# Audio-tower layer on eight cores: the first batch's token projection on split fp32r halves, with the opening's loads, readout row and warm-up rearranged

## The chip, the cores and the metric

The kernel runs on the 8 cores of one Trainium2 chip. Each core takes 4 of the 32 batches and all of the weights; no core talks to another. The metric is the device time of the slowest core in microseconds (us). The engines of a core are TensorE (PE, with its weight loads as PEld), VectorE (DVE), ScalarE (ACT), GpSimd (POOL) and SyncE (SP, which here only issues transfers).

## The reference, cut to what matters

```python
def tok(X, W, b):                                  # X: [batch, 256, 256], first row is the readout
    proj = other @ W[:d] + readout @ W[d:] + b     # 255 token rows; one readout row added to all
    return gelu(proj, approximate=False)
def attn(x):                                       # 16 heads of 64
    q, k, v = split(x @ qkv_w.T)
    return softmax(q @ k.T * scale + bias[rel_buckets]) @ v @ o_w.T
def ffn(x):                                        # int32 weights, dequantised by 1/127
    return (silu(x @ wg.T) * (x @ wu.T)) @ wd.T
h = tok(x, W, b)
h = h + attn(layernorm(h))
h = h + ffn(layernorm(h))
```

All inputs and outputs are float32.

## The kernel before

The program is written by hand, one instruction list for each engine. Each engine carries out its list strictly in order, and semaphores join the lists. No scheduler is at work: the order in the text is the order on the chip.

TensorE multiplies in two ways. A plain float32 matmul (written "fp32" here) shows as two records in the trace. A matmul on fp32r tiles shows as one. To keep float32 accuracy with fp32r, an operand is cut into a high half (its value rounded to fp32r) and a low half (the rest), and `split_mm` sums three products: high by high, high by low, low by high. ACT makes the high halves of the weights (`piece_high`), DVE the low ones (`piece_low`). For the integer FFN weights POOL makes the high halves (`integer_high`).

The opening, before the regular steps begin: PE runs 8 warm-up matmuls, forms the readout row (`readouts`: readout by w2, plus b), and computes the bias table (the matmul of `emb_sb` and `hot_sb`, signalled by `rel_mm`). `tokens(batch)` is the token projection of one batch: for each of two tiles, two fp32 matmuls with w1 and a third that adds the readout row. ACT follows with GELU, DVE and POOL with the layer norm, PE transposes the result (`norm_transposed`) and computes the queries and keys of head pair 0 (`queries_keys(0, 0)`).

After that, `step` runs for G = 0 to 35, one head pair per G, 8 to a batch. Scores of pair G, the transposes of the probabilities of pair G-1 (`probs_transposed`), the product with the values of G-2 (`values_probs`) and the output projection of G-3 (`project`) follow each other, with FFN work of the batch before between them. In step G = 1 the transposes stand ahead of the scores.

The bias table takes a way round through DRAM: DVE copies it to `moved` (`rel_out`), ACT issues a transfer to `bias_rows` (`rel_stored`), and SP then loads eight windows of it (`load_bias(g)`, 384 KB each). SP issues all loads from one list. `load_weights(j)` loads, for j = 0 to 9: 0 and 1 the queries' and keys' weights of heads 0 to 7, 2 the values' of these heads (wv), 3 and 4 queries and keys of heads 8 to 15, 5 their values, 6 wo, 7 wg, 8 wu, 9 wd. The wait for `rel_stored` stands in the middle of that list.

POOL's list has one place that matters here. `integer_high(16)` and `(17)`, which need wg (load 7), stand ahead of all steps. `INT_HI_AT = {0: (18,), 1: (19,), ...}` puts `integer_high(18)`, which needs wu (load 8), at the end of step 0, and thus ahead of `normalise_probs` of pair 0, the first instruction of step 1. PE's first transposes wait for the latter (`prob_done`):

```python
for n in INT_HI_EARLY:          # (16, 17): wg
    integer_high(n)
...
if pair(G - 1):
    normalise_probs(*pair(G - 1))
...
for n in INT_HI_AT.get(G, ()):  # at G = 0: 18, from wu
    integer_high(n)
```

Of the kernel before, what the change touches and what calls it, by code (L numbers as in the profile page):

```python
# [46 lines left out]
WINDOW = T + P  # L47

# [25 lines left out]
def tower_kernel(nc, x_cols, readout, tok_w, tok_b, emb, one_hot, w_qk, w_v, w_o, w_gate, w_up,  # L74
# [4 lines left out]
    with ctx:  # L79
# [48 lines left out]
        with ExitStack() as early:  # L128
            w1 = sb("w1", [P, KD, D], F32, early)
            w2 = sb("w2", [P, KD, D], F32, early)  # L130
            hot_sb = sb("hot_sb", [BUCKETS, REL], F32, early)
            r_sb = sb("r_sb", [B, D], F32, early)
# [4 lines left out]
            warm = sb("warm", [P, P], F32, early)  # L137
# [3 lines left out]
            lo_sum = sb("lo_sum", [1, 1], F32, early)  # L141
            squares = sb("squares", [P, F], F32, early)
# [15 lines left out]
        WARM_UP = 8  # L158
# [63 lines left out]
        r_out = sem("r_out")  # L222
# [83 lines left out]
        with nc.Block() as block:  # L306

            @block.sync
            def _(sp):
                def load_x(batch):  # L310
                    sp.dma_start(xt[:, batch], x_cols[batch]).then_inc(x_in[batch], 16)

                def load_weights(j):
                    sp.dma_start(loads[j][1], loads[j][0]).then_inc(piece_in[j], 16)


                def load_bias(g):
# [28 lines left out]
                load_weights(6)  # L346
                load_bias(1)
                load_weights(9)
                load_bias(2)
                for g in range(3, PAIRS):  # L350
                    load_bias(g)
                for batch in range(B):
                    store(batch)
                sp.wait_ge(out_free, 48 * B)

            @block.gpsimd
            def _(pool):
# [9 lines left out]
                pool.wait_ge(consts, 7)  # L367
# [47 lines left out]

                layer_rstd(0, 0)
# [41 lines left out]
            def _(pe):  # L458
# [18 lines left out]
                def tokens(batch, tiles=range(TT)):  # L477
                    pe.wait_ge(x_in[batch], 16)
                    for t in tiles:
                        dst = ps[:, tok_bank(batch, t), t * D:(t + 1) * D]  # L480
                        for k in range(KD):
                            pe.matmul(dst, xt[:, batch, t, k * P:(k + 1) * P], w1[:, k, :],  # L482
                                      start=(k == 0), stop=False)
                        if batch == 0 and t == 0:
                            pe.wait_ge(r_out, 1)
                        pe.matmul(dst, ident[0:B, batch:batch + 1].broadcast_to([B, P]), r_sb[:],  # L486
                                  start=False, stop=True).then_inc(tok_mm, 1)


                def keep_busy(n, bank=bank_qk):  # L490
                    for _ in range(n):
                        pe.matmul(ps[:, bank, 0:P], ident[:], ident[:], start=True, stop=True)

# [264 lines left out]
                for _ in range(WARM_UP):  # L758
                    pe.matmul(ps[:, bank_qk, 0:P], warm[:], warm[:], start=True, stop=True)
                pe.wait_ge(r_in, 48)  # L760
                pe.wait_ge(consts, 5)
                readouts()
                pe.wait_ge(w1_in, 16)
                tokens(0)
# [20 lines left out]
            def _(act):  # L785
# [150 lines left out]

                act.dma_start(rt[:], readout.rearrange("(k p) n -> p k n", p=P)).then_inc(r_in, 16)
                act.dma_start(b_row[:], tok_b.rearrange("(a n) -> a n", a=1)).then_inc(r_in, 16)
                act.dma_start(hot_sb[:], one_hot).then_inc(hot_in, 16)
                act.dma_start(emb_sb[:], emb).then_inc(hot_in, 16)  # L940
                act.wait_ge(consts, 3)
                act.activation(table[:, 0:1], table[:, 1:2], ACT.Gelu).then_inc(table_set, 1)
                piece_high(0)
                piece_high(1)
                gelu(0)
                piece_high(2)
                act.wait_ge(rel_out, 1)
                act.dma_start(rel_dram[:, 0:REL], rel_sb).then_inc(rel_stored, 16)
                piece_high(3)
                gelu(1)  # L950
                piece_high(4)
                norm_hi(0, 0)
                gelu(2)
                piece_high(5)
                queries_keys_hi(0, 0)
# [16 lines left out]
            def _(dve):  # L972
                def piece_low(n):
# [7 lines left out]
                    else:  # L981
                        dve.scalar_tensor_tensor(lo, loaded, scale, hi.bitcast(F32), ALU.mult,
                                                 ALU.subtract).then_inc(piece_lo, 1)

# [214 lines left out]
                def any_low_half():  # L1199
# [6 lines left out]
                dve.memset(warm[:], 1.0).then_inc(warm_set, 1)  # L1206
                dve.wait_ge(r_mm, 1)
                dve.tensor_copy(r_sb[:], ps[0:B, bank_t[0], 0:D]).then_inc(r_out, 1)
                piece_low(0)
                piece_low(1)  # L1210
                dve.wait_ge(rel_mm, 1)
                dve.tensor_scalar(rel_sb, ps[0:H, bank_s[0], 0:REL], -1.0, None, ALU.mult
                                  ).then_inc(rel_out, 1)
                layer_sums(0, 0, gelu_done)
                layer_var(0, 0)
                piece_low(2)
                piece_low(3)
                normalise(0, 0)
                norm_lo(0, 0)
                piece_low(4)  # L1220
                piece_low(5)
                queries_keys_lo(0, 0)
# [47 lines left out]
```

## Time and profile before

| | us |
|---|---|
| median of 3 runs | 277.12 |
| the three runs | 274.14, 277.12, 277.42 |
| span of the profiled execution, slowest core (core 6) | 271.4 |
| span of the fastest core (core 0) | 264.1 |
| PE busy (share of the span) | 251.4 (93%) |
| DVE, ACT, POOL busy | 207.6, 180.4, 152.8 |

The span runs from the first to the last instruction of a core. The profiled execution has no device time of its own on the page, so its span stands for it. The median of the runs is 5.7 us above that span, for what lies around the instructions and for the spread of runs. A change of the span is taken as a change of the time.

### The profile page before, as it was taken

Reading aid. Unit: us, or ns where it says so; the run is one execution under the profiler, and the core shown is the slowest. Engines: PE = TensorE matmul, PEld = TensorE weight load, DVE = VectorE, ACT = ScalarE, POOL = GpSimd, SP = SyncE. Lnnn points to the kernel's source line nnn. Section 1 sums busy time; section 2 is a strip of 40 time slices with the busy share of each in tenths; the row PEclk is TensorE's granted clock in tenths of the full one; section 3 lists DMA queues with packets and bytes.
Section 4 is the critical chain, followed back from the end, with each engine's and each line's share of the span. In section 5 each row is a group of like instructions: output and inputs, shape, how many; then the busy total and the mean of one; then the engine's idle time right before and its main releaser. Section 6 shows DMA issues by size and latency. Waiting matters only on the chain.

```text
span 271.4 us, 6160 instructions; the slowest of 8 cores (264.1 to 271.4 us)
## 1 busy us (share of the span) xinstructions
PE 251.4 (93%) x2258; PEld 221.9 (82%) x2258; DVE 207.6 (76%) x630; ACT 180.4 (66%) x497; POOL 152.8 (56%) x190
## 2 busy tenths in 40 slices
PE   8799998986789979999999999999999999888893
PEld 5445776976788879899999998999999999778793
DVE  0070467889978999988977999989778999877561
ACT  2132487777896887778876667788775778884060
POOL 3011212679677746996665469957546676573142
PEclk9655599999999999999999999999999999999999
DMA  5895999200000000000000000000001000000001
GB/s 132 230 308 166 247 249 271 82 0 0 2 0 4 1 4 2 0 2 1 2 0 2 17 26 4 0 2 0 2 0 42 1 4 2 0 4 0 20 21 43
DMA packets 8938, 12.85 MB, mean 47 GB/s; under 512 B 925, under 2 KB 6346, under 8 KB 8906
## 3 DMA queue, kind: packets, MB, share of 16 engines
q1 hardware_dynamic: 8504, 12.32, 16.4%
q8 instruction: 20, 0.33, 0.5%
q10 hardware_dynamic: 402, 0.11, 0.3%
q14 instruction: 12, 0.10, 0.1%
HBM read 11.34 MB, written 1.08 MB: 46 GB/s over the span
## 4 chain that ended last, share of the span: by engine, by line
PE 63%; DVE 15%; ACT 11%; issue 5%; DMA 2%; POOL 1%; SPq 0%; POOLq 0%; DVEq 0%; ACTq 0%
PE ps L464 35%; PE ps L563 7%; PE ps L534 7%; ACT prob L834 6%; PE ps L482 5%; PE ps L551 4%; DVE prob L1046 4%; PE ps L486 3%; DMA w<-tok_w 2%; DVE pT L1054 2%; DVE qk L1022 2%; PE ps L499 1%; ACT qk L820 1%; DVE heads L1082 1%; DVE heads L1084 1%
## 5 line engine op out<-in xcount | busy, mean ns | idle before, releaser
L394 POOL TENSOR_TENSOR prob<-prob,inv 128x510 f32<-128x510 f32 x63 | 64.3, 1039 | 48.1 <-DVE inv L1060 47.9
L834 ACT ACTIVATE prob<-prob,neg_top 128x255 f32<-128x255 f32 x128 | 63.5, 500 | 6.5 <-DVE neg_top L1046 6.4
L841 ACT ACTIVATE pT<-ps 128x512 fp32r<-128x512 f32 x64 | 34.8, 596 | 31.0 <-PE ps L551 31.0
L1046 DVE CUSTOM_DVE_ANT_0 prob<-ps,bias 128x255 f32<-128x255 f32 x128 | 47.3, 419 | 5.0 <-PE ps L534 4.1
L464 PE MATMUL ps<-xnT,wqk_hi 128*128 128x256 f32 x256 | 49.2, 291 | 0.6 <-DVE qk L1022 0.6
L563 PE MATMUL ps<-pT,v 128*128 128x256 f32 x256 | 39.1, 289 | 8.6 <-DVE pT L1054 8.4
L563 PEld LDWEIGHTS ps<-pT,v 128*128 128x128 f32 x256 | 33.8, 189 | 11.6 <-DVE pT L1054 10.2
L464 PEld LDWEIGHTS ps<-xnT,wqk_hi 128*128 128x128 f32 x256 | 40.2, 192 | 3.1 <-DVE qk L1022 1.0
L1054 DVE TENSOR_TENSOR pT<-ps,pT 128x512 fp32r<-128x512 f32 x64 | 41.6, 683 | 0.1
L464 PE MATMUL ps<-xnT,wqk_lo 128*128 128x256 f32 x128 | 36.3, 283 | 0.0
L534 PE MATMUL ps<-qk 64*128 64x256 f32 x384 | 31.4, 296 | 0.0
L464 PE MATMUL ps<-wo_hi,oT 128*128 128x256 f32 x128 | 28.1, 282 | 0.8 <-DVE oT L1074 0.8
L534 PEld LDWEIGHTS ps<-qk 64*128 64x128 f32 x384 | 24.7, 185 | 4.4 <-issue 0.3
L1022 DVE TENSOR_TENSOR qk<-ps,qk 128x512 fp32r<-128x512 f32 x32 | 21.8, 682 | 4.8 <-ACT qk L820 4.8
L464 PEld LDWEIGHTS ps<-xnT,wqk_lo 128*128 128x128 f32 x128 | 24.6, 192 | 0.0
L464 PE MATMUL ps<-wv_hi,xnT 128*128 128x512 f32 x64 | 23.6, 409 | 1.0 <-DVE wv_lo L980 0.7
L834 ACT ACTIVATION_READ_ACCUMULATOR prob<-prob,neg_top 128x1 f32 x128 | 24.4, 190 | 0.0
L402 POOL TENSOR_TENSOR oT<-heads,oT 128x256 fp32r<-128x256 f32 x31 | 22.9, 740 | 2.5
L464 PEld LDWEIGHTS ps<-wo_hi,oT 128*128 128x128 f32 x128 | 22.0, 189 | 1.1 <-DVE oT L1074 1.0
L846 ACT ACTIVATE moved<-ps 128x512 f32<-128x512 f32 x32 | 19.1, 597 | 5.0 <-PE ps L563 4.3
L551 PE MATMUL ps<-ident,prob 64*128 64x64 f32 x512 | 21.3, 222 | 0.4 <-POOL prob L394 0.4
L820 ACT ACTIVATE qk<-ps 128x512 fp32r<-128x512 f32 x32 | 18.8, 588 | 2.9 <-PE ps L464 2.9
(106 smaller groups left out, 473.4 us busy)
## 6 DMA issues: line engine op xcount, KB each, us to landing
bias<-bias_rows SPq DMA_DIRECT2D x8, 384.0 KB, 12.2
wqk_raw<-w_qk SPq DMA_DIRECT2D x4, 512.0 KB, 11.1
xt<-x_cols SPq DMA_DIRECT2D x4, 256.0 KB, 9.4
wv_raw<-w_v SPq DMA_DIRECT2D x2, 512.0 KB, 12.4
wo_raw<-w_o SPq DMA_DIRECT2D x1, 1024.0 KB, 12.0
wg_raw<-w_gate SPq DMA_DIRECT2D x1, 768.0 KB, 14.2
wu_raw<-w_up SPq DMA_DIRECT2D x1, 768.0 KB, 8.0
wd_raw<-w_down SPq DMA_DIRECT2D x1, 768.0 KB, 15.1
```

Of the source, the lines that this page charges most:

```text
L394: pool.tensor_tensor(pr, pr, by, ALU.mult).then_inc(prob_done, 1)
L402: pool.tensor_tensor(oT[:, g % 2, 1, :], heads[:], oT[:, g % 2, 0, :].bitcast(F32), ALU.subtract).then_inc(o_lo, 1)
L464: mm = pe.matmul(dst, lhs(a, k), rhs(b, k), start=(start and n == 0), stop=(stop and n == last), skip_group_check=skip)
L534: mm = pe.matmul(ps[:, bank_s[hh], t * T:(t + 1) * T], qk[r, g % 2, a, t * P:(t + 1) * P], qk[r, g % 2, b, T:2 * T], start=(n == 0), stop= ...
L551: mm = pe.transpose(ps[:, bank_t[half], c:c + DH], prob[r, g % 2, hh, t, k * P:(k + 1) * P], ident[r, r])
L563: mm = pe.matmul(ps[:, bank_a, hh * T:(hh + 1) * T], v[:, k, g, hh * P:(hh + 1) * P], pT[:, hh, b, k, :], start=(b == 0 and k == 0 and hh ...
L820: act.activation(qk[:, g % 2, 0], ps[:, bank_qk, :], ACT.Copy).then_inc(qk_hi, 1)
L834: ex = act.activation(pr, pr, ACT.Exp, bias=neg_top[:, g % 2, hh, t:t + 1], scale=-1.0, accum_out=total[:, g % 2, hh, t:t + 1])
L841: act.activation(transposed(0, half), transposed_in(half), ACT.Copy).then_inc(pT_hi, 1)
L1022: dve.tensor_tensor(qk[:, g % 2, 1], ps[:, bank_qk, :], qk[:, g % 2, 0].bitcast(F32), ALU.subtract).then_inc(qk_lo, 1)
L1046: ins = dve.tensor_tensor_reduce(prob[:, g % 2, hh, t, 0:S], ps[:, bank_s[hh], t * T:t * T + S], falling(2 * g + hh, WINDOW - 1 - b0), 1.0 ...
L1054: dve.tensor_tensor(transposed(1, half), transposed_in(half), transposed(0, half).bitcast(F32), ALU.subtract).then_inc(pT_lo, 1)
```

## The change

- PE: the warm-up grows from 8 fp32 matmuls of 128 columns to 44 fp32r matmuls of 256. The bias table is computed ahead of the readout row. `tokens(0)` works on split halves of x and w1, `tokens(1)` to `tokens(3)` stay fp32. Fillers (`keep_warm`, fp32r matmuls whose result nobody reads) stand ahead of and behind the first batches' work: 6, 8, 8 and 8. `tokens(2)` moves behind `queries_keys(0, 0)`.
- The readout row is added from `r_rows` and `pick`, both fp32r: its high half in rows 0 to 3, its low half in rows 32 to 35, in one matmul over 128 rows.
- POOL makes the high half of x of batch 0, ACT that of w1, DVE both low halves.
- ACT issues the loads of the bias table's inputs first, and the transfer to `bias_rows` ahead of the readout's half and the first GELU.
- SP's list: w1 before w2, x of batch 1 earlier, the wait for `rel_stored` after wv's first half (load 2), and the bias windows threaded between the remaining weights.

```diff
-        WARM_UP = 8
+        WARM_UP = 44
...
+                sp.dma_start(w1[:], tok_w[0:D, :].rearrange("(k p) n -> p k n", p=P)).then_inc(w1_in, 16)
+                load_x(0)
                 sp.dma_start(w2[:], tok_w[D:2 * D, :].rearrange("(k p) n -> p k n", p=P)).then_inc(r_in, 16)
-                load_x(0)
-                sp.dma_start(w1[:], tok_w[0:D, :].rearrange("(k p) n -> p k n", p=P)).then_inc(w1_in, 16)
+                load_x(1)
                 load_weights(0)
-                load_x(1)
                 load_weights(1)
+                load_x(2)
                 load_x(3)
-                load_x(2)
-                load_weights(4)
                 load_weights(2)
-                load_weights(3)
-                load_weights(5)
-                load_weights(7)
                 sp.wait_ge(rel_stored, 16)
                 load_bias(0)
+                load_weights(3)
+                load_weights(4)
+                load_bias(1)
+                load_weights(6)
+                load_bias(2)
+                load_weights(5)
+                load_bias(3)
+                load_weights(7)
+                load_bias(4)
                 load_weights(8)
...
+                def x_high():
+                    pool.wait_ge(x_in[0], 16)
+                    for t in range(TT):
+                        pool.tensor_copy(x_hi[:, t, :], xt[:, 0, t, :]).then_inc(x_split_hi, 1)
...
+                        if batch == 0:
+                            pe.wait_ge(x_split_lo, t + 1)
+                            split_mm(dst, lambda a, k: (x_hi, x_lo)[a][:, t, k * P:(k + 1) * P],
+                                     lambda b, k: (w1_hi, w1_lo)[b][:, k, :], range(KD), stop=False)
...
-                        pe.matmul(dst, ident[0:B, batch:batch + 1].broadcast_to([B, P]), r_sb[:],
+                        pe.matmul(dst, pick[:, batch:batch + 1].broadcast_to([P, P]), r_rows[:],
                                   start=False, stop=True).then_inc(tok_mm, 1)
...
+                keep_warm(WARM_UP)
                 pe.wait_ge(hot_in, 32)
                 pe.matmul(ps[0:H, bank_s[0], 0:REL], emb_sb[:], hot_sb[:], start=True, stop=True
                           ).then_inc(rel_mm, 1)
+                pe.wait_ge(r_in, 48)
+                pe.wait_ge(consts, 9)
+                readouts()
+                keep_warm(6)
+                tokens(0)
+                keep_warm(8)
                 tokens(1)
-                tokens(2, [0])
+                keep_warm(8)
                 norm_transposed(0, 0)
-                tokens(2, [1])
+                keep_warm(8)
                 queries_keys(0, 0)
+                tokens(2)
                 tokens(3)
```

Three places show how the lists move. SP's list of the kernel before, from the third wqk load to the second bias window (`load_weights(4)` to `load_bias(1)`; wqk, wv, wg, wu, wo are the weights, bias the windows):

```order
L314 DMA wqk_raw<-w_qk 128x2x512
L314 DMA wv_raw<-w_v 128x2x512
L314 DMA wqk_raw<-w_qk 128x2x512
L314 DMA wv_raw<-w_v 128x2x512
L314 DMA wg_raw<-w_gate 128x2x768
L320 DMA bias<-bias_rows 128x2x384
L314 DMA wu_raw<-w_up 128x2x768
L314 DMA wo_raw<-w_o 128x8x256
L320 DMA bias<-bias_rows 128x2x384
```

The same place of the changed kernel, SP's list from wv's first half to wu:

```order
L324 DMA wv_raw<-w_v 128x2x512
L330 DMA bias<-bias_rows 128x2x384
L324 DMA wqk_raw<-w_qk 128x2x512 x2
L330 DMA bias<-bias_rows 128x2x384
L324 DMA wo_raw<-w_o 128x8x256
L330 DMA bias<-bias_rows 128x2x384
L324 DMA wv_raw<-w_v 128x2x512
L330 DMA bias<-bias_rows 128x2x384
L324 DMA wg_raw<-w_gate 128x2x768
L330 DMA bias<-bias_rows 128x2x384
L324 DMA wu_raw<-w_up 128x2x768
```

wu was the first weight behind the first bias window; it is now the sixth, behind five windows. wg stood ahead of the wait and stands behind it now.

POOL's list of the changed kernel, from its new split of x (x_hi) to the first probabilities (prob):

```order
L387 CAST x_hi<-xt 128x256 x2
L397 TENSOR_TENSOR rstd<-var_eps,minus_half 128x2
L434 CAST wg_hi<-wg_raw 128x768 x2
L434 CAST wu_hi<-wu_raw 128x768
L414 TENSOR_TENSOR prob<-prob,inv 128x2x255 x2
L434 CAST wu_hi<-wu_raw 128x768
```

Before, the list is the same from rstd on. The casts of wg and wu have not moved against the probabilities.

PE's list of the changed kernel, from the end of batch 0's tokens (r_rows by pick adds the readout row) to the start of the first queries and keys:

```order
L515 MATMUL ps<-r_rows,pick 128x256
L526 MATMUL ps<-warm 128x256 x8
L510 MATMUL ps<-w,xt 128x256 x2
L515 MATMUL ps<-r_rows,pick 128x256
L510 MATMUL ps<-w,xt 128x256 x2
L515 MATMUL ps<-r_rows,pick 128x256
L526 MATMUL ps<-warm 128x256 x8
L534 MATMUL ps<-ident,normed 128x128 x4
L526 MATMUL ps<-warm 128x256 x8
L485 MATMUL ps<-xnT,wqk_hi 128x256 x2
```

Before, the fp32 tokens of batch 1 and the first tile of batch 2 stood between, without fillers.

## Rows read from the trace of the kernel before

**Rows 1.** The page: the span in 40 slices, granted clock in tenths.

```profile
PEclk9655599999999999999999999999999999999999
```

**Rows 2.** Stretches of core 6: bounds, length, busy (instructions), clock, DMA share, GB/s.

```profile
6.70:8.45 1.75, 0.00 (x0) 0.00 (x0) 0.41 (x1) 0.00 (x0) 0.00 (x0) 1.00 0.56 99
9.20:29.45 20.25, 20.25 (x40) 9.87 (x40) 6.26 (x14) 4.83 (x10) 2.60 (x3) 0.50 0.87 240
29.45:32.60 3.15, 3.15 (x15) 3.06 (x14) 0.69 (x1) 1.36 (x4) 0.00 (x0) 0.50 0.95 306
43.40:53.80 10.40, 9.71 (x102) 8.79 (x102) 8.92 (x31) 8.73 (x21) 4.05 (x5) 1.00 0.53 161
```

**Rows 3.** Timeline of PE, core 6: start, length, work, count [idle before].

```profile
1.04 3.78 PE L759 MATMUL ps<-warm 128*128 128x128 f32 x16 [1.04 <-DVE warm L1206]
11.13 2.08 PE L482 MATMUL ps<-w,xt 128*128 128x256 f32 x4
34.10 1.13 PE L482 MATMUL ps<-w,xt 128*128 128x256 f32 x4
35.78 0.98 PE L534 MATMUL ps<-qk 64*128 64x256 f32 x12
43.38 0.71 PE L551 MATMUL ps<-ident,prob 64*128 64x64 f32 x16
45.55 0.48 PE L464 MATMUL ps<-wv_hi,xnT 128*128 128x512 f32 x1 [0.69 <-DVE wv_lo L980]
```

**Rows 4.** Stretches of core 0, the fastest, with the same columns.

```profile
7.60:19.10 11.50, 11.50 (x42) 6.31 (x42) 4.98 (x12) 3.61 (x8) 1.00 (x1) 1.00 0.96 255
...
22.20:25.70 3.50, 3.50 (x12) 2.46 (x11) 1.78 (x4) 2.30 (x5) 1.44 (x2) 0.53 0.95 352
```

**Rows 5.** Timeline of PE, core 0: the same two landmarks.

```profile
27.52 0.98 PE L534 MATMUL ps<-qk 64*128 64x256 f32 x12
35.11 0.71 PE L551 MATMUL ps<-ident,prob 64*128 64x64 f32 x16
```

**Rows 6.** Timeline of POOL, core 6.

```profile
26.29 1.60 POOL L414 CAST wg_hi<-wg_raw 128x768 fp32r<-128x768 int32 x2 [7.00 <-DMA wg_raw<-w_gate]
32.92 0.83 POOL L414 CAST wu_hi<-wu_raw 128x768 fp32r<-128x768 int32 x1 [5.04 <-DMA wu_raw<-w_up]
39.33 1.04 POOL L394 TENSOR_TENSOR prob<-prob,inv 128x510 f32<-128x510 f32 x1 [5.58 <-DVE inv L1060]
```

**Rows 7.** The chain that ended last, core 6: fp32r matmuls of 256 columns.

```profile
29.52 2.86 PE ps L464 x12
...
56.08 0.71 PE ps L464 x6
```

**Rows 8.** Transfers, core 6: issues, KB each, us from issue to landing.

```profile
emb_sb<-emb ACTq DMA_DIRECT2D x1, 2.0 KB, 7.6
bias_rows<-moved ACTq DMA_DIRECT2D x1, 31.9 KB, 7.5
wo_raw<-w_o SPq DMA_DIRECT2D x1, 1024.0 KB, 12.0
```

**Rows 9.** Timeline of ACT, core 6: the table load for Exp.

```profile
36.57 1.28 ACT L960 ACT_TABLE_LOAD   x1
```

**Rows 10.** Timeline of ACT's and SP's issues, core 6.

```profile
2.22 0.46 ACTq L940 DMA_DIRECT2D emb_sb<-emb  x1
...
16.91 0.32 ACTq L948 DMA_DIRECT2D bias_rows<-moved  x1
...
24.41 0.37 SPq L320 DMA_DIRECT2D bias<-bias_rows  x1
...
25.34 0.47 SPq L314 DMA_DIRECT2D wo_raw<-w_o  x1
```

**Rows 11.** Transfers that write or read bias_rows, core 1 (the least is the write).

```profile
DMA to landing us min/median/max: 5.7/11.5/15.6
```

**Rows 12.** The last bias window's transfer alone, issued at 38.1 us.

```profile
bias<-bias_rows SPq DMA_DIRECT2D x1, 384.0 KB, 11.9
```

More of the change, by code:

```diff
@@ L47 @@
 WINDOW = T + P
+R_LO = 32
 PARTS = ((0, 0), (0, 1), (1, 0))
@@ L136, in tower_kernel @@
             ones_row = sb("ones_row", [1, P], F32, early)
-            warm = sb("warm", [P, P], F32, early)
+            warm = sb("warm", [P, D], F32R, early)
+            w1_hi = sb("w1_hi", [P, KD, D], F32R, early)
+            w1_lo = sb("w1_lo", [P, KD, D], F32R, early)
+            r_rows = sb("r_rows", [P, D], F32R, early)
+            pick = sb("pick", [P, B], F32R, early)
             ones_col = sb("ones_col", [P, 1], F32, early)
@@ L141, in tower_kernel @@
             lo_sum = sb("lo_sum", [1, 1], F32, early)
+            with ExitStack() as until_tokens:
+                x_hi = sb("x_hi", [P, TT, KD * P], F32R, until_tokens)
+                x_lo = sb("x_lo", [P, TT, KD * P], F32R, until_tokens)
             squares = sb("squares", [P, F], F32, early)
@@ L221, in tower_kernel @@
         r_mm = sem("r_mm")
-        r_out = sem("r_out")
+        r_hi, r_lo = sem("r_hi"), sem("r_lo")
+        picked = sem("picked")
+        w1_split_hi, w1_split_lo = sem("w1_split_hi"), sem("w1_split_lo")
+        x_split_hi, x_split_lo = sem("x_split_hi"), sem("x_split_lo")
         bias_in = [sem(f"bias_in{g}") for g in range(PAIRS)]
@@ L414, in integer_high @@
                     pool.tensor_copy(hi, loaded).then_inc(int_hi, 1)
+                x_high()
                 layer_rstd(0, 0)
@@ L474, in readouts, with tokens @@
                               ).then_inc(r_mm, 1)
-                def tokens(batch, tiles=range(TT)):
-                    pe.wait_ge(x_in[batch], 16)
-                    for t in tiles:
+                def tokens(batch):
+                    if batch == 0:
+                        pe.wait_ge(w1_split_lo, 1)
+                    for t in range(TT):
                         dst = ps[:, tok_bank(batch, t), t * D:(t + 1) * D]
-                        for k in range(KD):
-                            pe.matmul(dst, xt[:, batch, t, k * P:(k + 1) * P], w1[:, k, :],
-                                      start=(k == 0), stop=False)
+                        if batch == 0:
+                            pe.wait_ge(x_split_lo, t + 1)
+                            split_mm(dst, lambda a, k: (x_hi, x_lo)[a][:, t, k * P:(k + 1) * P],
+                                     lambda b, k: (w1_hi, w1_lo)[b][:, k, :], range(KD), stop=False)
+                        else:
+                            pe.wait_ge(x_in[batch], 16)
+                            for k in range(KD):
+                                pe.matmul(dst, xt[:, batch, t, k * P:(k + 1) * P], w1[:, k, :],
+                                          start=(k == 0), stop=False)
                         if batch == 0 and t == 0:
-                            pe.wait_ge(r_out, 1)
-                        pe.matmul(dst, ident[0:B, batch:batch + 1].broadcast_to([B, P]), r_sb[:],
+                            pe.wait_ge(r_lo, 1)
+                            pe.wait_ge(picked, 2)
+                        pe.matmul(dst, pick[:, batch:batch + 1].broadcast_to([P, P]), r_rows[:],
                                   start=False, stop=True).then_inc(tok_mm, 1)
@@ L492, in keep_busy, with keep_warm @@
                         pe.matmul(ps[:, bank, 0:P], ident[:], ident[:], start=True, stop=True)
+                def keep_warm(n, width=D):
+                    for _ in range(n):
+                        pe.matmul(ps[:, bank_qk, 0:width], warm[:, 0:P], warm[:, 0:width],
+                                  start=True, stop=True)
                 def norm_transposed(n, batch):
@@ L757, in _ @@
                 pe.wait_ge(warm_set, 1)
[L758 to L764, printed above, removed]
+                keep_warm(WARM_UP)
                 pe.wait_ge(hot_in, 32)
@@ L935, in step, with w1_high, readouts_high @@
                         gated_hi(B - 2, 4 + g)
+                def w1_high():
+                    act.wait_ge(w1_in, 16)
+                    act.activation(w1_hi[:], w1[:], ACT.Copy).then_inc(w1_split_hi, 1)
+                def readouts_high():
+                    act.wait_ge(r_mm, 1)
+                    act.wait_ge(consts, 9)
+                    act.activation(r_rows[0:B, :], ps[0:B, bank_t[0], 0:D], ACT.Copy).then_inc(r_hi, 1)
+                act.dma_start(emb_sb[:], emb).then_inc(hot_in, 16)
+                act.dma_start(hot_sb[:], one_hot).then_inc(hot_in, 16)
                 act.dma_start(rt[:], readout.rearrange("(k p) n -> p k n", p=P)).then_inc(r_in, 16)
                 act.dma_start(b_row[:], tok_b.rearrange("(a n) -> a n", a=1)).then_inc(r_in, 16)
-                act.dma_start(hot_sb[:], one_hot).then_inc(hot_in, 16)
-                act.dma_start(emb_sb[:], emb).then_inc(hot_in, 16)
                 act.wait_ge(consts, 3)
                 act.activation(table[:, 0:1], table[:, 1:2], ACT.Gelu).then_inc(table_set, 1)
+                w1_high()
+                act.wait_ge(rel_out, 1)
+                act.dma_start(rel_dram[:, 0:REL], rel_sb).then_inc(rel_stored, 16)
+                readouts_high()
+                gelu(0)
                 piece_high(0)
                 piece_high(1)
-                gelu(0)
                 piece_high(2)
-                act.wait_ge(rel_out, 1)
-                act.dma_start(rel_dram[:, 0:REL], rel_sb).then_inc(rel_stored, 16)
                 piece_high(3)
                 gelu(1)
-                piece_high(4)
                 norm_hi(0, 0)
                 gelu(2)
+                queries_keys_hi(0, 0)
+                piece_high(4)
                 piece_high(5)
-                queries_keys_hi(0, 0)
                 for n in HI_BEFORE_GELU:
@@ L1204, in any_low_half @@
                     dve.tensor_scalar(ffn_has_lo[:], lo_sum[:], 0.0, None, ALU.is_gt).then_inc(lo_reduced, 1)
[L1206 to L1210, printed above, removed]
+                dve.memset(warm[:].bitcast(F32), 1.0).then_inc(warm_set, 1)
+                dve.wait_ge(consts, 9)
+                dve.tensor_copy(pick[0:B, :], ident[0:B, 0:B]).then_inc(picked, 1)
+                dve.tensor_copy(pick[R_LO:R_LO + B, :], ident[R_LO:R_LO + B, R_LO:R_LO + B]
+                                ).then_inc(picked, 1)
                 dve.wait_ge(rel_mm, 1)
```

33 lines of the change are left out of this document (23 added, 10 removed).

## The prediction

> **What bounds the kernel now.** I began with the slices [rows 1]. PE is busy almost throughout, and its granted clock is full everywhere except in slices 1 to 5. The changed lines all lie there or before, so the steady part can move only as a whole. The stretches of the slowest core show what goes wrong [rows 2]: PE sits idle from 6.70 to 8.45 us, waiting for w1, and then works for 20.25 us at 0.50 of the clock, 1.2 instead of 2.4 GHz. A tile's two fp32 matmuls take 2.08 us there and 1.13 us at full clock [rows 3]. The fp32 work did not bring the clock back in those 20 us; 3.15 us of fp32r work did [rows 2].
>
> Core 0 is a free experiment. Its clock stayed full during the same fp32 work [rows 4]. Its first scores stand at 27.52 us instead of 35.78, its first transposes at 35.11 instead of 43.38 [rows 3, 5], and its span is 264.1 instead of 271.4 us. What the opening loses at the transposes therefore reaches the end nearly whole: 8.3 us there, 7.3 at the end. So the landmark of this prediction is the end of the first transposes of the probabilities, at 43.38 + 0.71 = 44.1 us on core 6. Everything behind it moves with it.
>
> The second resource is the load stream. The 16 DMA engines are 0.87 to 0.95 busy from 9 to 33 us [rows 2]. One wait leans on it: POOL casts wg and wu as they land, at 26.29 and 32.92 us, and the first probabilities follow at 39.33 us, waiting for DVE and not for a load [rows 6]. The slack for wu is 39.33 - 33.75 = 5.6 us.
>
> **Part 1: PE's work in the opening.** An fp32r matmul of 256 columns costs 0.71/6 = 0.12 us at full clock and 2.86/12 = 0.24 at half [rows 7]. At the start 16 records of 128 columns took 3.78 us, 0.24 each: the slow rate [rows 3]. I estimate that the 44 warm-up matmuls run 4.0 us slow (17 of them) and 27 more at 0.12, until 1.04 + 4.0 + 3.2 = 8.3 us. The bias table's inputs, whose second landed 7.6 us after its issue at 2.22, now head ACT's list and are there by then [rows 8, 10]. Then: bias table, one fp32 matmul, 1.0 (estimated as twice a 256-column fp32 record pair at full clock, 1.13/2 each) to 9.3; readout row 1.7 to 11.0; 6 fillers 0.7 to 11.7; tokens(0), 14 fp32r matmuls, 1.7 to 13.4; 8 fillers 1.0; tokens(1), two tiles of 1.13 + 0.12, 2.5 to 16.9; 8 fillers 1.0; norm transposes 0.7; 8 fillers 1.0 to 19.6; queries and keys 1.4 to 21.0; tokens(2) and (3) 5.0 to 26.0 us. The splits on POOL, ACT and DVE (of 0.4 to 0.7 us each, estimated from the same operations on other tiles) are hidden behind fillers except for a few tenths. The first scores would stand at 26 us, 9.8 earlier than before. ACT has more behind its GELU now: pieces 4 to 9 all stand between the first queries' half and GELU of batch 3, and its Exp table load, 0.8 us behind the scores before (36.57 against 35.78 [rows 3, 9]), comes about 2 us later against them. From scores to the end of the transposes the kernel before takes 8.3 us. Taken alone, part 1 puts the landmark at 26 + 8.3 + 2 = 36.3 us: **7.8 us earlier**.
>
> **Part 2: the load order.** Everything SP issues behind the wait for `rel_stored` waits for the bias table's way through DRAM. The table is ready at 9.3 us, copied by DVE (0.7) and issued by ACT at about 10.1, against 16.91 before. That transfer took 7.5 us to land, since it shares the engines with the loads [rows 8, 10]; on core 1 it took 5.7 [rows 11]. With less queued ahead of it than on core 6 I take 6.9: the wait ends at 17.0 us, against 24.41. Ahead of it SP has now only 3.1 MB of loads instead of 5.5, so the stream has just run out by then.
>
> Behind it, up to the end of wu, stand five windows, wqk's two other loads, wo, wv's other half, wg and wu: 5 x 384 + 3 x 512 + 1024 + 768 + 768 = 6016 KB. The trace has nearly this amount in one piece: from 24.41 to the landing of the last window at 38.1 + 11.9 = 50.0 us it moved 8 x 384 + 768 + 1024 + 768 = 5632 KB in 25.6 us, of which 1.9 went to the rest of wg, which landed at 26.29 [rows 6, 10, 12]. That is 238 KB per us, and 6016 KB take 25.3 us. The wqk and wv loads have longer rows than the windows and should go somewhat faster, the start from an empty queue costs about one us: I take 25.5. wu lands at 17.0 + 25.5 = **42.5 us**, where it landed at 32.9 before. Its deadline with part 1 is about 32 us.
>
> **What takes the place of the clock loss.** POOL's list is strict: cast of wu 0.83, then two normalisations of about 1.0 each [rows 6], so the second half of the probabilities is ready at 42.5 + 0.15 + 0.83 + 2.05 = 45.5, and PE's last 8 transposes end at 45.9 us: 1.8 us later than 44.1. Queued behind PE's wait are the scores of pair 1, the values and all else; ACT and DVE wait for these. Two corrections. In the kernel before, PE waits 0.69 us for DVE's low half of wv at 45.55 [rows 3]; in the long stall that piece gets done: -0.7. And PE has then been idle for some 8 us. An idle stretch of 1.75 us was followed by the half clock [rows 2], so PE restarts at half. Two rows show how long a way back takes, 3.15 us of fp32r work and 4 us at the start, and the stretch after the landmark is dense (9.71 of 10.40 us busy [rows 2]): half of 4 us, +2.0. Its bounds are 0 (ACT and DVE hide it) and 3.
>
> Sum: +1.8 - 0.7 + 2.0 = **+3.1 us**, a span of 274.5 and a time of 277.12 + 3.1 = **280.2 us**. All that part 1 wins lies ahead of the stall and vanishes in it. If the clock should fall during tokens(2) and (3), 9.3 us instead of 5.0, that too would be hidden: 36.3 + 4.3 is still before 45.9.
>
> Bounds: the wait ends between 15.8 and 18.5 us. The stream's 6016 KB take 22.5 us to 28.5: a window, wu and wo, 2176 KB, landed between 26.3 and 25.34 + 12.0 = 37.3 us, at 198 KB per us, the slow side, and 29.45 to 32.60 us shows 306 GB/s, 299 KB per us, the fast side, but neither lasts [rows 2, 8, 10]. So wu lands between 38.3 and 47.0, and the sum lies between -2 and +8 us: 275 to 285.
>
> **Rivals.** (a) *The load stream keeps pace and the gain comes through.* It needs wu by about 32 us, 6016 KB in 15 us, 400 KB per us; the fastest stretch in the rows has 344 [rows 4]. Time 277.1 - 7.8 = 269.3. Chance 0.07.
> (b) *The stream is faster than before, but not enough.* The last windows landed within a few us of each other, and cores no longer differ in when they ask. Core 0 shows 352 GB/s, 344 KB per us, in one stretch of 3.5 us [rows 4]. If that held, wu would land at 17.0 + 1.0 + 17.5 = 35.5, the transposes would end at 38.9: 277.1 - 5.2 - 0.7 + 0.5 (a stall of 3 us, perhaps at full clock) = 271.7 us. Chance 0.10.
> The Trainium skill, "DMA: Bandwidth & Descriptors", Specifications, gives a core about 358 GB/s of HBM bandwidth; by that rule (b) is what happens. The rows behind the sum show 238 KB per us where all eight cores load at once, and the forecast goes by them.
> (c) *Slower by over 2%.* The five windows and wo go at the slow rate of 198 KB per us, and the slowest of eight cores sets the time. At that rate throughout wu would land at 17.0 + 30.4 = 47.4. It decides from a landing at 44.9 us on; at 46.5, four us after the forecast's landing, the sum is +1.8 + 4.0 - 0.7 + 2.0 = +7.1, 284.2 us. Chance 0.22.
> (d) *The change doesn't do what it says*: the clock falls in spite of the fillers. Worth nothing while the stall stands, see above; inside the forecast.
>
> **The numbers.** The forecast (stall on wu, within 2%) has 0.61, (a) 0.07, (b) 0.10, (c) 0.22. Two per cent is 5.5 us: faster is below 271.6, slower above 282.7. That is about what a measurement of this kernel can tell from no change. Faster: (a) and half of (b), with a little for an unforeseen gain, 0.13. Slower 0.22, same 0.65. The range 272.5 to 285 leaves out (a), the faster half of (b) and the end of (c).
>
> **What would show it.** In the profile after: PE at full clock through the tokens, first scores near 26 us (if at 30 or later, part 1 is wrong); `bias_rows` issued at 10 and the first window at 17 us; the cast of wu at about 42.5 us with a DMA wait ahead of it; PE idle for some 8 us ahead of the first transposes; half clock for 3 to 4 us behind them. The prediction is wrong if wu lands by 36 us, or if the probabilities do not wait for it.

## The result, and the profile after

| | before | after |
|---|---|---|
| median of 5 runs, us | 277.06 | 282.21 |
| lowest and highest | 274.14, 277.42 | 281.40, 284.15 |
| span of the profiled execution, slowest core | 271.4 (core 6) | 280.1 (core 4) |
| end of the first transposes on that core | 44.1 | 50.2 |

The ratio is 1.029 (95% interval 1.020 to 1.037): slower. Like all ratios below it leaves out executions in which cores of one die ran longer at a lower clock; in the traces below that clock is 0.81 of full speed, begins at 16 to 26 us (in the run with the filled stall ahead of its fillers) and lasts until about 180 us, and executions and cores without it are called undisturbed. The quotient of the medians in the table is 1.019. The kernel before is the one that scatters: in 26 further executions, run beside the experiments below, it took 269.7 to 277.6 us.

The slices of the page, granted clock and GB/s, beside [rows 1]. Counted from 1, the opening now runs at full clock up to slice 5. The loss sits in slices 6 to 8, and the load stream goes on to slice 7, with a dip in slice 3. (The short fall in slice 12 isn't the change's: five of the eight cores have one there in either kernel.)

```profile
PEclk9999975599979999999999999999999999999998
...
GB/s 132 288 143 225 284 291 234 34 0 2 0 2 1 2 1 4 0 2 0 4 2 0 2 38 4 0 2 0 2 2 1 42 0 2 0 4 0 2 37 42
```

The timeline of PE on core 4 (start, length, work, count, idle before), which answers to [rows 3]:

```profile
1.18 7.15 PE L526 MATMUL ps<-warm 128*128 128x256 f32 x44 [1.18 <-DVE warm L1258]
8.26 1.02 PE L795 MATMUL ps<-hot_sb,emb_sb 32*16 32x511 f32 x2
...
14.05 1.03 PE L510 MATMUL ps<-w,xt 128*128 128x256 f32 x4
...
25.33 0.98 PE L569 MATMUL ps<-qk 64*128 64x256 f32 x12
...
33.65 0.50 PE L485 MATMUL ps<-xnT,wqk_hi 128*128 128x256 f32 x2 [2.74 <-DVE qk L1074]
...
48.65 0.69 PE L586 MATMUL ps<-ident,prob 64*128 64x64 f32 x8 [13.34 <-POOL prob L414]
49.55 0.69 PE L586 MATMUL ps<-ident,prob 64*128 64x64 f32 x8 [0.21 <-POOL prob L414]
50.01 1.62 PE L569 MATMUL ps<-qk 64*128 64x256 f32 x12
```

Up to the scores the opening is as good as promised: fp32 tokens at 1.03 us, scores at 25.33 instead of 35.78. Then PE does what it can until 35.3, with one wait of 2.74 us for DVE on the way, and stands idle for 13.34 us. POOL's timeline on the same core, against [rows 6], says for what:

```profile
43.75 1.60 POOL L434 CAST wg_hi<-wg_raw 128x768 fp32r<-128x768 int32 x2 [27.85 <-DMA wg_raw<-w_gate]
46.68 0.83 POOL L434 CAST wu_hi<-wu_raw 128x768 fp32r<-128x768 int32 x1 [1.33 <-DMA wu_raw<-w_up]
47.47 2.03 POOL L414 TENSOR_TENSOR prob<-prob,inv 128x510 f32<-128x510 f32 x2
```

Core 4's chain that ended last runs through the same place (start, length, what):

```profile
32.30 14.32 DMA wu_raw<-w_up
46.62 0.05 issue
46.68 0.83 POOL wu_hi L434
47.51 2.00 POOL prob L414 x2
49.51 0.04 issue
49.55 0.69 PE ps L586 x6
```

Stretches of core 4, with the columns of [rows 2]: the clock falls behind the idle time, and PE works at half speed until about 56 us.

```profile
14.00:18.00 4.00, 4.00 (x30) 3.79 (x29) 3.09 (x9) 2.81 (x7) 1.07 (x1) 1.00 0.52 143
18.00:22.00 4.00, 2.85 (x22) 2.58 (x20) 1.29 (x2) 0.20 (x1) 0.00 (x0) 1.00 0.86 172
22.00:26.00 4.00, 3.91 (x27) 3.33 (x27) 1.50 (x3) 2.68 (x7) 0.00 (x0) 1.00 1.05 211
...
38.00:42.00 4.00, 0.00 (x0) 0.00 (x0) 1.89 (x3) 2.15 (x4) 0.00 (x0) 0.62 1.09 303
42.00:46.00 4.00, 0.00 (x0) 0.00 (x0) 0.00 (x0) 0.00 (x0) 1.60 (x2) 0.50 0.97 240
...
50.00:54.00 4.00, 4.00 (x24) 3.29 (x21) 2.15 (x10) 2.42 (x7) 0.27 (x1) 0.50 0.06 22
54.00:58.00 4.00, 4.00 (x21) 3.64 (x20) 2.62 (x7) 1.82 (x6) 2.04 (x2) 0.74 0.00 0
```

ACT's and SP's issues on core 4, against [rows 10]: the bias table leaves at 10.03 instead of 16.91, the wait ends at 15.2 instead of 24.4.

```profile
10.03 0.32 ACTq L990 DMA_DIRECT2D bias_rows<-moved  x1
```

```profile
15.22 0.38 SPq L330 DMA_DIRECT2D bias<-bias_rows  x1
```

Across the eight cores of after, wu is cast at 43.3 to 47.0 us (median 45.3), the first transposes end at 46.9 to 50.5, and from there to the end of the span it takes 227.5 to 230.0 us (median 229.3). Before, that rest was 227.0 to 228.3 (median 227.6). The landmark (the end of the first transposes) plus a nearly constant rest thus gives every core's span, in both kernels; the experiments are read by it.

### The profile page after: what moved, and what is told of

The parts are those of the page before. It is cut to its first block, busy times and chain, and to the rows that moved or that the text cites. A ratio compares the mean times of both kernels' runs of the same rounds, so it can differ in the third digit from the quotient of the medians.

```text
span 280.1 us, 6281 instructions; the slowest of 8 cores (275.1 to 280.1 us)
## 1 busy us (share of the span) xinstructions
PE 246.5 (88%) x2312; PEld 226.8 (81%) x2312; DVE 209.5 (75%) x635; ACT 181.0 (65%) x499; POOL 153.8 (55%) x194
## 4 chain that ended last, share of the span: by engine, by line
PE 57%; DVE 15%; ACT 7%; DMA 7%; SPq 6%; issue 5%; POOL 2%; POOLq 0%; DVEq 0%
PE ps L485 34%; PE ps L569 8%; PE ps L598 7%; DMA wu_raw<-w_up 5%; PE ps L586 4%; ACT prob L870 4%; DVE prob L1098 4%; SPq L324 3%; SPq L330 3%; DVE pT L1106 3%; PE ps L526 3%; DMA bias_rows<-moved 2%; DVE qk L1074 1%; ACT pT L877 1%; POOL prob L414 1%
## 5 line engine op out<-in xcount | busy, mean ns | idle before, releaser
L598 PE MATMUL ps<-pT,v 128*128 128x256 f32 x256 | 39.3, 291 | 7.6 <-DVE pT L1106 7.4
L586 PE MATMUL ps<-ident,prob 64*128 64x64 f32 x512 | 22.0, 225 | 14.0 <-POOL prob L414 14.0
L569 PE MATMUL ps<-qk 64*128 64x256 f32 x384 | 32.6, 305 | 0.1
L586 PEld LDWEIGHTS ps<-ident,prob 64*128 64x128 f32 x512 | 20.3, 141 | 14.9 <-issue 13.5
L569 PEld LDWEIGHTS ps<-qk 64*128 64x128 f32 x384 | 26.0, 194 | 4.5 <-issue 0.6
L485 PE MATMUL ps<-wo_hi,oT 128*128 128x256 f32 x128 | 28.7, 286 | 0.8 <-DVE oT L1126 0.8
L485 PE MATMUL ps<-wv_hi,xnT 128*128 128x512 f32 x64 | 24.6, 425 | 0.4 <-DVE neg_top L1098 0.2
L870 ACT ACTIVATION_READ_ACCUMULATOR prob<-prob,neg_top 128x1 f32 x128 | 24.4, 191 | 0.0
```

The lines of the kernel that those rows point to most:

```text
L485: mm = pe.matmul(dst, lhs(a, k), rhs(b, k), start=(start and n == 0), stop=(stop and n == last), skip_group_check=skip)
L569: mm = pe.matmul(ps[:, bank_s[hh], t * T:(t + 1) * T], qk[r, g % 2, a, t * P:(t + 1) * P], qk[r, g % 2, b, T:2 * T], start=(n == 0), stop= ...
L586: mm = pe.transpose(ps[:, bank_t[half], c:c + DH], prob[r, g % 2, hh, t, k * P:(k + 1) * P], ident[r, r])
L598: mm = pe.matmul(ps[:, bank_a, hh * T:(hh + 1) * T], v[:, k, g, hh * P:(hh + 1) * P], pT[:, hh, b, k, :], start=(b == 0 and k == 0 and hh ...
L870: ex = act.activation(pr, pr, ACT.Exp, bias=neg_top[:, g % 2, hh, t:t + 1], scale=-1.0, accum_out=total[:, g % 2, hh, t:t + 1])
```

## The experiments

Theory T: the stall on wu swallows the opening's gain, and the kernel is slower by as much as wu is late. Rival R: something in the new opening itself (fillers, the new order of PE's work, ACT's longer list) costs the time. Two runs cross the two halves of the change.

**The new opening with the old load list.**

```diff
-   load_weights(2); wait(rel_stored); load_bias(0); load_weights(3); ...
+   load_weights(4), (2), (3), (5), (7); wait(rel_stored); load_bias(0);
+   load_weights(8), (6); load_bias(1); load_weights(9); load_bias(2) ... (7)
```

> The changed kernel with SP's list as before from the fourth weights' load on (loads 4, 2, 3, 5 and 7 ahead of the wait, then window 0, 8, 6, window 1, 9, windows 2 to 7); PE, ACT, DVE and POOL as changed. Theory (the load order costs, the fp32r opening gains): wg lands by 26 and wu by 32 us, the first transposes end at 36 to 37 us, the clock stays full, and the time is 269 to 270 us, 7 to 8 below the kernel before. Rival (the opening on fp32r is itself no gain, since loads bound it): 277. Rival (loads collide and wu lands at 36 us): 273.

Measured: 268.64 us, ratio to before 0.976 (0.973 to 0.980). wu is cast at 28.7 to 31.2 us, ahead of the first probabilities, and the transposes end at 36.3 to 39.2. R falls: the new opening gains. On the slowest core (2) POOL has cast wu and then stands idle for 3.24 us until DVE lets it start on the probabilities:

```profile
28.68 0.91 POOL L431 CAST wu_hi<-wu_raw 128x768 fp32r<-128x768 int32 x1 [2.13 <-DMA wu_raw<-w_up]
32.82 1.04 POOL L411 TENSOR_TENSOR prob<-prob,inv 128x510 f32<-128x510 f32 x1 [3.24 <-DVE inv L1109]
```

**The old opening with the new load list.** The same exchange in the kernel before.

> The kernel before, with SP's new list from wv's first half on; nothing else changed. Theory: the wait for the bias table ends at some 22 us as the table is later here, wu lands 29 to 31 us behind it at 51 to 53, the first transposes end at 55 to 56 instead of 44.1, and PE restarts at half clock. Time 277 + 12 + 3 = 290 to 293 us. Rival (the new load order is harmless by itself and the loss comes from the new work in the opening): 277.

Measured: 282.70 us, ratio 1.028 (1.025 to 1.031): the direction as expected, the size too large, since the shorter list ahead of the wait lets it end at 15.4 to 18.7 us even here, not at 22. Three cores happened to keep their clock through the opening and had their scores at 23.3 to 23.7 us, the five others at 32.1 to 38.5; the transposes ended at 44.2 to 48.1 on the three and 49.6 to 51.8 on the five, all of them behind a wu cast at 40.7 to 48.0. With the new list it hardly matters what the opening does: old opening 1.028, new opening 1.029. With the old list it does: 1 against 0.976.

**POOL's order alone.** The casts of wg and wu stand behind the probabilities; the loads stay late.

```diff
-INT_HI_EARLY = (16, 17)
-INT_HI_AT = {0: (18,), 1: (19,), 5: (20,), 7: (21,)}
+INT_HI_EARLY = ()
+INT_HI_AT = {3: (16, 17), 4: (18,), 5: (19,), 6: (20,), 7: (21,)}
```

> The changed kernel with its load order kept, and POOL's casts of wg and wu moved from ahead of the first probabilities into steps 3 to 5. Theory (the probabilities wait for wu behind POOL's list): the first transposes no longer wait for POOL and end by 37 us. The next late load is then wv's second half (it landed at 38.8 us on core 4): the values' matmul behind the scores waits for its low half until about 41.3 us, where it started at 51.6. PE stands still for some 4 us instead of 13. Time 282.2 - 9 = about 273, with 1 us either way for the clock. Rival (the stall is the load stream itself, whatever POOL's order): no change, 282.

Measured: 273.05 us, ratio 0.992 (0.987 to 0.996). The transposes end at 35.4 to 37.7 us, median 36.3, which is what the prediction gave for part 1 alone. So it is POOL's strict order that carries the late load to PE. Five cores keep the gain, with a rest of 228.0 to 229.0 us, but cores 0, 2 and 7 don't. The PE timeline of the slowest (0) shows what is late next, wv's other half:

```profile
36.89 0.82 PE L586 MATMUL ps<-ident,prob 64*128 64x64 f32 x16
37.52 0.95 PE L569 MATMUL ps<-qk 64*128 64x256 f32 x12
41.99 0.77 PE L485 MATMUL ps<-wv_hi,xnT 128*128 128x512 f32 x1 [3.52 <-DVE wv_lo L1027]
```

The wait of 3.52 us, 0.69 on the five cores as before, and the half clock behind it (0.50 from 42 to 46 us) lengthen the rest to 233.5 us on that core.

**The stall filled.** 110 fillers keep PE busy until the probabilities are there.

```diff
 if G == 1:
     transpose_banks_free()
+    keep_warm(110, bank_o)
     probs_transposed(0, 0)
```

> The changed kernel with 110 fillers (fp32r matmuls of 256 columns, 12 us at full clock, into a free bank) ahead of the first transposes of the probabilities; it measures what the half clock behind the stall costs. In the changed kernel on core 4 PE ran at half clock from 48.65 to 56.0 us. Theory: the landing of wu is unchanged, the clock stays full or nearly so, and the time falls by 3 to 3.7 us to about 279. Rival (ACT and DVE hide it): 282, no change.

Timeline of PE, core 5:

```profile
35.05 13.35 PE L526 MATMUL ps<-warm 128*128 128x256 f32 x110
48.33 0.71 PE L586 MATMUL ps<-ident,prob 64*128 64x64 f32 x16
48.85 0.96 PE L569 MATMUL ps<-qk 64*128 64x256 f32 x12
```

The scores behind the stall take 0.96 us instead of 1.62. The rest behind the landmark is 227.0 us (median of the six undisturbed cores) instead of 229.3: the half clock behind the stall costs 2.3 us. Most of it is there at the next pair's transposes, which end 7.5 us behind the landmark here and 8.8 to 10.2 (median 9.4) in the changed kernel. Before, that stretch took 8.3 us at full clock, PE's wait of 0.7 for wv's low half included; here that wait is gone. The one undisturbed execution took 280.3 us against 282.2, less of a gain than expected, and one execution gives no ratio. The fillers also outlast the wait on some cores (on core 6 the transposes end 6.3 us behind the cast of wu, in the changed kernel 3.6), so the rest is the better measure.

This run has the changed kernel's loads and so repeats their timing: wu is cast at 41.9 to 47.2 us, median 45.1.

That leaves the disputed number, the time of the stream from the wait's end to wu. Four runs take it apart. In the changed kernel the median core needs 9.5 us for the first 1408 KB (window 0 and two wqk loads), 148 KB per us, and 20.3 us for the 4608 KB behind them, 227 KB per us. The second rate is about the 238 of the forecast; the first is not.

**Nothing queued behind wu.** SP waits for wu before it issues the rest.

```diff
 load_weights(8)
+sp.wait_ge(piece_in[8], 16)
 load_bias(5)
```

> The changed kernel, but SP issues windows 5 to 7 and wd only once wu has landed. It tests why wu landed at 43.3 to 47.0 us where 42.5 was forecast. Theory (skew: the transfer engines run ahead into what is queued behind wu, while the slowest of them still has parts of wu): with nothing behind it wu lands 3 to 4 us earlier, the cast starts at 40 to 43 us, and the time falls by 3 us against the changed kernel. Rival (the stream is simply slow, some 200 KB per us from an empty queue on): the cast of wu stays at 43 to 47 us, the time within 1 us of the changed kernel.

Measured: wu cast at 41.5 to 44.4 us, median 43.0, 2.3 earlier than in the changed kernel and 2.1 earlier than in its repeat; the first 1408 KB take 9.5 us as before, the other 4608 KB 18.1. The undisturbed execution took 279.0 us. So a load in mid-queue shares the engines with those queued behind it, for some 2 us where 3 to 4 were expected. The cores' ranges overlap, so the size is a rough one.

**Windows 1 to 4 behind wu.** The order is then 0, wqk twice, wo, wv, wg, wu, and 4480 KB in place of 6016.

> The changed kernel, with windows 1 to 4 of the bias table moved behind wu: 4480 KB instead of 6016 up to wu. Theory (every KB ahead counts alike, 28.1 to 31.5 us for 6016 KB): 21 to 23.5 us behind the wait's end at 15.2, so the cast of wu starts at 36 to 39 us, the first transposes end near 42, and the time falls 7 to 9 us below the changed kernel's. Window 1 then lands behind wu and may become the next late load. Rival (the windows cost more than their bytes, since they are read from one small table that was just written): wu by 34 us, and the time near the 269 of the old load order. Rival (the windows cost nothing beside the weights): no change.

No execution was undisturbed (280.4 to 284.4 us), so the time decides nothing here. Measured: wu cast at 35.9 to 38.7 us on the six undisturbed cores, whose spans are 265.9 to 271.8 us. 1536 KB less ahead of wu make it some 8 us earlier, so the windows count like other loads. A row of core 2 (POOL's timeline):

```profile
38.38 0.83 POOL L431 CAST wu_hi<-wu_raw 128x768 fp32r<-128x768 int32 x1 [1.01 <-DMA wu_raw<-w_up]
```

**The queue not emptied.** Two loads move ahead of the wait; the bytes up to wu are the same.

```diff
-wait(rel_stored); load_bias(0); load_weights(3); load_weights(4)
+load_weights(3); load_weights(4); wait(rel_stored); load_bias(0)
```

> Two more loads (wqk 3 and 4, 1024 KB) stand ahead of the wait for the bias table, so that the queue is not empty when the wait ends; the bytes up to wu are the same. In the changed kernel the median core casts wu at 45.3 us: 15.25 at the wait's end, 9.5 for the first 1408 KB, 20.3 for the other 4608. Theory A (the emptied queue and its restart cost the time that the forecast lacks): no thin stretch between 14 and 26 us, wu cast at 41 to 42.5 on the median core. Theory B (the mix of transfers runs at about 200 KB per us whether or not the queue runs empty): wu cast at 44.5 to 46.

Measured: wu cast at 39.1 to 43.3 us, median 42.0; transposes' end at 42.6 to 46.9, spans 270.9 to 276.6 against 275.1 to 280.1. It is still slower than the kernel before: 278.4 us against 272.5, one execution each. The stretch in which the changed kernel's engines stood half empty is full here (core 4), though the next is still slow:

```profile
14.00:18.00 4.00, 4.00 (x30) 3.79 (x29) 2.85 (x10) 3.11 (x7) 1.07 (x1) 1.00 1.03 268
18.00:22.00 4.00, 2.85 (x24) 2.68 (x23) 1.86 (x3) 0.60 (x1) 0.00 (x0) 1.00 0.88 114
```

```profile
41.91 0.83 POOL L434 CAST wu_hi<-wu_raw 128x768 fp32r<-128x768 int32 x1 [1.70 <-DMA wu_raw<-w_up]
```

**No wait at all.** The windows come from an input with the same row lengths. The kernel leaves out the bias table, so its output isn't the layer's.

```diff
-    window = bass.AP(tensor=rel_dram.tensor, offset=2 * g * (REL + 1), ...)
+    window = bass.AP(tensor=one_hot.tensor, offset=2 * g * REL, ...)
...
-sp.wait_ge(rel_stored, 16)
 load_bias(0)
```

> Leaves out the bias table: the windows are read from one_hot, an input, with the same rows and sizes and in the same order, and SP waits for nothing ahead of them (the wait for rel_stored stands before the last window, and once on ACT). The loads up to wu are then one unbroken stream of 9152 KB. Theory A (emptied queue): at 234 KB per us from 2 us on wu is cast at about 41 us. Theory B (the mix is slow, the windows above all): 44 us or later, with the slow stretches wherever windows are on the way.

Measured: wu cast at 39.3 to 46.6 us, median 41.8; 279.3 us against 272.5 before, one execution each. wu is no earlier than with two loads moved, so those already avoid the cost of the emptied queue: 3.3 us on the median core. Both runs speak for theory A on the median. But with one unbroken stream the cores still differ by 7 us, and core 4 casts wu no sooner than in the changed kernel (46.56 against 46.68), as theory B had it:

```profile
46.56 0.83 POOL L434 CAST wu_hi<-wu_raw 128x768 fp32r<-128x768 int32 x1 [3.13 <-DMA wu_raw<-w_up]
```

Why some cores get less of the memory isn't settled; the mechanism behind the slow first 1408 KB isn't either, only that a queue kept full avoids most of it.

**Fillers.** The fast version (old load list) without its 30 fillers of the opening, with the warm-up kept:

```diff
-keep_warm(6) ... keep_warm(8) ... keep_warm(8) ... keep_warm(8)
```

> The kernel with the old load order (e2_old_loads), without the 30 fillers between the opening's matmuls; the warm-up of 44 stays. Theory A (the fillers are what keeps the clock up): the clock falls within the opening on most cores, the first scores come at 29 to 33 us instead of 26, and the time rises by 2 to 5 us. Theory B (the long warm-up and the missing idle stretch keep it up; the fillers only delay): scores at 25 us and the time 0 to 2 us below e2_old_loads.

Measured: scores at 27.0 to 27.7 us on the four undisturbed cores instead of 25.3 to 26.4, between theory A's 29 to 33 and theory B's 25. The clock falls on all eight cores between 16 and 28 us; on core 6 it is 0.71 between 22 and 26:

```profile
18.00:22.00 4.00, 1.90 (x13) 1.70 (x12) 2.14 (x4) 0.60 (x1) 0.00 (x0) 0.87 1.01 359
22.00:26.00 4.00, 4.00 (x18) 3.54 (x18) 0.00 (x0) 0.28 (x1) 1.59 (x2) 0.71 1.01 223
```

So the fillers keep the clock in that stretch and bring the scores 1 to 2 us forward. What that is worth in time is not shown: the one undisturbed execution took 269.8 us, against 268.2 to 269.0 with the fillers on another chip and 267.6 to 271.2 on a third.

**Fillers where they are lacking.** With the old load list PE still idles for 2.4 to 3.7 us ahead of the queries of pair 2, and on three of eight cores it restarts at half clock. PE's timelines of core 2, where it does, and of core 4, where it doesn't:

```profile
35.26 0.80 PE L482 MATMUL ps<-xnT,wqk_hi 128*128 128x256 f32 x2 [3.06 <-DVE qk L1071]
...
38.12 1.12 PE L583 MATMUL ps<-ident,prob 64*128 64x64 f32 x16
```

```profile
35.07 0.51 PE L482 MATMUL ps<-xnT,wqk_hi 128*128 128x256 f32 x2 [3.05 <-DVE qk L1071]
...
36.68 0.71 PE L583 MATMUL ps<-ident,prob 64*128 64x64 f32 x16
```

```diff
+if G == 1:
+    pe.wait_ge(gelu_done, count(1, B - 1)); keep_warm(26, bank_o)
 if pair(G + 1) and G > 0:
     pe.wait_ge(qk_lo, ...)
```

> The kernel with the old load order (e2_old_loads), plus 26 fillers (2.9 us at full clock, into a free bank) in the idle stretch of about 3 us ahead of pair 2's queries and keys in step 1, behind which half of the cores dropped to half clock until 42 us. Theory: the clock stays full on all cores, the first transposes end 1 to 2 us earlier on the slow ones, and the time falls by 1 to 2 us, to 267. Rival (the steps there are bound by ACT and DVE): no change. Danger: more columns on all eight cores may bring the 0.81 clock that followed the filled stall in e4_stall_filled.

The same place with the fillers (core 5):

```profile
31.90 3.27 PE L523 MATMUL ps<-warm 128*128 128x256 f32 x26
35.13 0.51 PE L482 MATMUL ps<-xnT,wqk_hi 128*128 128x256 f32 x2
...
36.74 0.71 PE L583 MATMUL ps<-ident,prob 64*128 64x64 f32 x16
```

No core falls to half clock there. The spans are 263.8 to 264.9 us instead of 263.9 to 266.4. The undisturbed executions took 266.8 and 268.0 us. To measure it against the old load list alone, both ran again on one chip.

> The kernel of the run with fillers ahead of the queries of pair 2, once more, beside the old load list alone on one chip. If the fillers are worth what the single profiled executions show (1 to 2 us), it stands 0.3 to 0.7% below the old load list; if they are worth nothing, the two agree within 0.3%. Against the kernel before: about 0.97.

> The changed kernel with SP's old load list, once more, on the same chip: 0.973 to 0.980 of the kernel before, as it was the first time.

Measured: medians of 267.73 and 269.62 us, ratios to before 0.974 (0.967 to 0.981) and 0.982 (0.974 to 0.991). The undisturbed executions took 266.7 to 268.3 us with the fillers and 267.6 to 271.2 without, five each, 0.6% apart in the mean. That goes the expected way, but the intervals of the ratios overlap, so it isn't shown. Both versions beat the kernel before and the changed one. Over the two runs of each, 7 of 16 cores fell to half clock ahead of pair 2's queries without these fillers and none with them.

## Why the prediction was right and wrong

**The place and the mechanism were right.** The opening keeps its clock, with scores at 25.3 us (26 predicted) and `bias_rows` issued at 10.03 (10.1). The stall on wu lies ahead of the first transposes, the cast of wu has a DMA wait ahead of it, and the low half of wv is no longer waited for. What keeps PE from the probabilities is POOL's list, as the prediction had it: with the casts moved the stall is gone.

**The step that failed is the stream's time: "I take 25.5", for the 6016 KB from the wait's end to wu.** It took 28.1 to 31.4 us, 31.4 on core 4, 192 KB per us; on six of eight cores that is beyond the 28.5 that the prediction gave as its slow bound, though its own slow rate of 198 KB per us makes 30.4. The wait itself ended 1.8 us earlier than the 17.0 predicted, so wu was cast at 46.7 instead of 42.6, and the transposes ended at 50.2 instead of 45.9. On the median core the excess of some 4 us has two measured sources, which overlap, as together they would make 5.6. The emptied queue costs 3.3 us, where the prediction set "about one us" without a row behind it and then rounded most of it away. And the rate of 238 KB per us was read from the drain of the queue to its last byte, while wu has others behind it that share the engines: 2.3 us. The core that casts wu last lies 1.7 us beyond the median one. By the prediction's words this is rival (c), with 0.22, whose example (a landing at 46.5 us) is nearly the landing measured; the forecast of no change outside 2% had more weight than it should. The signs were in its own text: 198 KB per us was its slow bound, read from loads in mid-queue, which is what wu is.

The Trainium skill, "DMA: Bandwidth & Descriptors", Specifications, has about 358 GB/s of memory bandwidth for a core. Single stretches of 4 us reach 303 here on core 4, and 359 on a core of another run, but the stream up to wu doesn't come near it. Rival (b), which rested on such a stretch, is refuted.

**The base of the sum was off the other way.** The span of the profiled execution rose by 8.7 us, the median by 5.1. The prediction set the median 5.7 us above the profiled span. In the runs of after the time lies 1.8 us above the span of the slowest core (281.86 against 280.1), and so it does in all 26 further executions of before (1.7 to 1.9), so the profiled execution of before was a fast one by nearly 4 us. Which execution is fast goes with the clock that its cores happened to keep: over these 26, cores with a mean clock of 1.00 have spans of 259.0 to 262.5 us, those with 0.93 or less 275.5 to 275.8. The forecast was 5.6 us short in the span (274.5 against 280.1) and only 2.0 in the time, and that it lay so near in the time is luck: the error of the span and that of the base point opposite ways.

**The half clock's price was right by luck too.** The prediction took half of 4 us, 2.0, and 2.3 were measured. But on core 4 the half clock lasted from the restart at 48.65 to about 56.1 us, not 3 to 4 us; half of these 7.4 would be 3.7, and part of that is hidden. The idle time before it was 13.34 us, not 8. The premise was weak as well: an idle time of 1.75 us ahead of w1 was followed by the half clock on core 6, but core 0 of the kernel before idled 1.20 us there and kept its clock until 22 us, and core 3 idled 0.63 us and lost it:

```profile
7.60 1.13 PE L482 MATMUL ps<-w,xt 128*128 128x256 f32 x4 [1.20 <-DMA w<-tok_w]
```

```profile
7.99 1.13 PE L482 MATMUL ps<-w,xt 128*128 128x256 f32 x4 [0.63 <-DMA w<-tok_w]
```

**Part 1's 7.8 us were too many.** With the old list the slowest core's transposes end at 39.2, 4.9 us earlier than before, not 7.8, and the time falls by 5 to 6. The way from scores to transposes took 12.9 us on that core where 10.3 was set: PE idles 3.06 us ahead of the queries of pair 2, where before it idled 0.6, and the half clock follows on that core. The stall hid this error too.

## What to carry to other kernels

Find the one landmark behind which the rest of the span is constant, and ask of each edit when it moves that landmark on the slowest core; a gain ahead of a wait for a load is worth nothing until the load comes. Price a load in mid-queue by all that is queued around it and by loads in mid-queue of the trace, never by the drain of the last bytes, and don't let a queue run empty behind a wait when other loads could go ahead of it. Where one engine's strict list ties a weight that is needed late to a result that is needed now, move the work, or the load.

## What the runs showed of the hardware

An emptied load queue came back slowly: DMA share 0.52 in the first 4 us, and then 172 and 211 GB/s at a share of 0.86 and 1.05, where 277 and 289 follow. A full share is thus no sign of a full rate. With the loads of all eight cores in one unbroken stream, equal transfers were through between 39.3 and 46.6 us.

The length of an idle time on PE did not decide whether the half clock followed. With the old load list, idle times of 2.44, 3.06 and 3.68 us ahead of pair 2's queries were followed by it on three cores (on core 2 queries at 0.80 us, transposes at 1.12 instead of 0.71), and idle times of 2.42 to 3.05 us on the five others were not. With 26 fp32r fillers in 3.27 us in that place, no core of 16 fell.

At half clock PE stayed there for 20.25 us of unbroken fp32 work [rows 2], and in the changed kernel (core 4) for 7.4 us behind the stall, with fp32r matmuls for all but 0.2 us.
